# The two dense cross attentions of an eight-layer kernel, written anew with half batches in four lanes

## The diff under test

Both dense layers call a new function. A unit is now half a batch; four units (two batches) make a turn, 16 turns, and every unit has a lane of two banks. Each engine runs one slot per unit, and a slot holds one step of units of up to five ages. The score products take 32 rows: partitions 32g to 32g+31 hold the queries of heads 4g to 4g+3, the keys are spread only over these four heads (128 rows by 4 by 77), and the spreading is one VectorE instruction that reads the projection in PSUM. The means and inverse deviations of the 32 batches are made ahead of the pipeline in two portions (4 and 28 batches), and ScalarE takes a batch's two columns out of a table.

```diff
@@ -1274,6 +1274,312 @@
+def half_pipeline(eng, ages, slot):
+    def numbers(i):
+        return i, eng.snap(i + 1) if not isinstance(i, int) else i + 1
+    def turn(at, slots=UNITS):
+        for s in range(slots):
+            age = []
+            for j in range(ages):
+                n = at((s - j) // UNITS)
+                q = (s - j) % UNITS
+                age.append((q, q // 2, q % 2, n) if n else None)
+            slot(age)
+    known = lambda i: numbers(i) if 0 <= i < TURNS else None
+    for i in range(2):
+        turn(lambda d: known(i + d))
+    with eng.Fori(2, TURNS) as i:
+        held = {0: numbers(i), -1: numbers(i - 1)}
+        turn(lambda d: held[d])
+    turn(lambda d: known(TURNS + d), ages - 1)
+def wait_earlier(eng, sem, turns):
+    if not isinstance(turns, int) or turns > 0:
+        eng.wait_ge(sem, turns)
+DENSE_AGES = 5
+def dense_attention(nc, a, k, ps, w):
...
+        table, stat, mv, ve, rstd = (m.sb(n, s) for n, s in (("table", [128, B, 2]), ("stat", [128, B, 6]), ("mv", [128, B, 2]),
+                                                             ("ve", [128, B]), ("rstd", [128, B])))
+        cmask = m.sb("cmask", [128, 4])
+        scal, xn, xnT, ctxT = (m.lanes(n, s, n=PAIRS) for n, s in (("scal", [128, 2]), ("xn", [128, 128]), ("xnT", [128, 128]),
+                                                                  ("ctxT", [128, S2])))
+        qT, kbd, vx, o, oT, yb = (m.lanes(n, s, n=PAIRS) for n, s in (
+            ("qT", [128, 128]), ("kbd", [128, 4, S2]), ("vx", [S2, XH, XD + 1]), ("o", [128, XH, XD]), ("oT", [128, 128]), ("yb", [128, 128])))
+        probs, pT = m.lanes("probs", [128, HG, S2]), m.lanes("pT", [S2, HG, 128])
+        nm, rd = m.lanes("nm", [128, HG]), m.lanes("rd", [128, HG])
...
+        def score_view(l):
+            return ps[:, 2 * l:2 * l + 2, 0:4 * S2].rearrange("p x (j s) -> p x j s", s=S2)
+        def sum_view(l):
+            return ps[:, 2 * l, 0:HG * (XD + 1)].rearrange("p (h d) -> p h d", d=XD + 1)
...
+                def scores(l, p, h, n):
+                    pe.wait_ge(q_ready[p], n[1])
+                    pe.wait_ge(kbd_ready[p], n[1])
+                    pe.wait_ge(v_ready[p], n[1])
+                    if h == 1:
+                        wait_earlier(pe, yb_ready[p], n[0])
+                    pe.sem_inc(passed, 1)
+                    for x in range(2):
+                        g = 2 * h + x
+                        last = nc.tensor.matmul(ps[:, 2 * l + x, 0:4 * S2], qT[p][32 * g:32 * g + 32, :],
+                                                kbd[p][32 * g:32 * g + 32, :, :].rearrange("p h s -> p (h s)"), start=True, stop=True)
+                    last.then_inc(s_ps[l], 1)
+                def probs_turn(l, p, h, n):
+                    pe.wait_ge(p_ready[l], n[1])
+                    for j in range(HG):
+                        last = nc.tensor.transpose(ps[0:S2, 2 * l + j // 4, (j % 4) * 128:(j % 4 + 1) * 128], probs[l][:, j, :], k["ident"][:, :])
+                    last.then_inc(pT_ps[l], 1)
...
+                def slot(age):
+                    if age[2]:
+                        project(*age[2])
+                    if age[4]:
+                        values_sum(*age[4])
+                    if age[1]:
+                        x_turn(*age[1])
+                    if age[3]:
+                        probs_turn(*age[3])
+                    if age[4]:
+                        out_turn(*age[4])
+                    if age[2]:
+                        scores(*age[2])
+                    if age[4]:
+                        out_project(*age[4])
+
+                half_pipeline(pe, DENSE_AGES, slot)
...
+                def statistics(b0, b1):
+                    for b in range(b0, b1):
+                        nc.vector.bn_stats(stat[:, b, :], k["x"][:, b, :]).then_inc(stats_ready, 1)
+                    dve.wait_ge(stats_ready, b1)
+                    for b in range(b0, b1):
+                        last = nc.vector.bn_aggr(mv[:, b, :], stat[:, b, :])
+                    last.then_inc(moments_ready, 1)
+                def mean_and_scale(j, b0, b1):
+                    dve.wait_ge(powered, j)
+                    nc.vector.tensor_copy(table[:, b0:b1, 0], mv[:, b0:b1, 0])
+                    nc.vector.tensor_copy(table[:, b0:b1, 1], rstd[:, b0:b1]).then_inc(table_ready, 1)
...
+                def spread_keys(l, p, h, n):
+                    if h == 0:
+                        dve.wait_ge(qkv_ps[p], n[1])
+                        for i in range(2):
+                            wait_earlier(dve, s_ps[l + i], n[0])
+                        nc.vector.scalar_tensor_tensor(out=kbd[p][:, :, :], in0=bc(ps[:, 2 * l, 128:128 + S2], 1, 4), scalar=w["bk"][:, 0:1],
+                                                       in1=bc(cmask[:, :], 2, S2), op0=ALU.add, op1=ALU.mult).then_inc(kbd_ready[p], 1)
...
+                def largest(l, p, h, n):
+                    dve.wait_ge(s_ps[l], n[1])
+                    nc.vector.tensor_reduce(nm[l][:, :].rearrange("p (x j) -> p x j", x=2), score_view(l), AX.X, ALU.max).then_inc(max_ready[l], 1)
+
+                def less_largest(l, p, h, n):
+                    wait_earlier(dve, pT_ps[l], n[0])
+                    dve.wait_ge(max_ready[l], n[1])
+                    nc.vector.tensor_tensor(probs[l][:, :, :].rearrange("p (x j) s -> p x j s", x=2), score_view(l),
+                                            bc(nm[l][:, :].rearrange("p (x j) -> p x j", x=2), 3, S2), ALU.subtract).then_inc(sub_ready[l], 1)
...
+                def slot(age):
+                    if age[1]:
+                        add_biases_q(*age[1])
+                    if age[4]:
+                        add_to_stream(*age[4])
+                    if age[0]:
+                        normalise(*age[0])
+                    if age[1]:
+                        add_biases_v(*age[1])
+                    if age[3]:
+                        inverse_sums(*age[3])
+                        outputs(*age[3])
+                    if age[1]:
+                        largest(*age[1])
+                        less_largest(*age[1])
+                    if age[3]:
+                        add_out_bias(*age[3])
+                    if age[0]:
+                        spread_keys(*age[0])
+
+                statistics(0, 4)
+                for p in range(PAIRS):
+                    nc.vector.memset(vx[p][:, :, XD:XD + 1], 1.0)
+                nc.vector.tensor_reduce(cmask[:, :], k["headmask"][:, :].rearrange("p (g j) -> p j g", g=4), AX.X, ALU.add).then_inc(made, 1)
+                dve.wait_ge(made, 1)
+                nc.vector.tensor_scalar(cmask[:, :], cmask[:, :], scale, None, ALU.mult).then_inc(made, 1)
+                mean_and_scale(1, 0, 4)
+                statistics(4, B)
+                mean_and_scale(2, 4, B)
+                dve.wait_ge(made, 2)
+                dve.sem_inc(passed, 1)
+                half_pipeline(dve, DENSE_AGES, slot)
...
+                def take_columns(l, p, h, n):
+                    if h == 0:
+                        act.wait_ge(table_ready, 1 if isinstance(n[0], int) and n[0] < 2 else 2)
+                        wait_earlier(act, xn_ready[p], n[0])
+                        act.sem_inc(passed, 1)
+                        nc.scalar.copy(scal[p][:, :], cols(table, n[0] * PAIRS + p)).then_inc(scal_ready[p], 1)
...
+                def slot(age):
+                    if age[4]:
+                        oT_copy(*age[4])
+                    if age[0]:
+                        take_columns(*age[0])
+                    if age[3]:
+                        pT_copy(*age[3])
+                    if age[2]:
+                        exponent(*age[2])
+                    if age[0]:
+                        xT_copy(*age[0])
+
+                half_pipeline(act, DENSE_AGES, slot)
...
+                def inverse_deviations(j, b0, b1):
+                    pool.wait_ge(moments_ready, j)
+                    nc.gpsimd.tensor_tensor(ve[:, b0:b1], mv[:, b0:b1, 1], bc(k["eps"][:, 0], 1, b1 - b0), ALU.add).then_inc(eps_added, 1)
+                    pool.wait_ge(eps_added, j)
+                    nc.gpsimd.tensor_tensor(rstd[:, b0:b1], ve[:, b0:b1], bc(k["minus_half"][:, 0], 1, b1 - b0), ALU.pow).then_inc(powered, 1)
+
+                inverse_deviations(1, 0, 4)
+                inverse_deviations(2, 4, B)
...
@@ -2514,7 +2820,7 @@
                 normalise_all(nc, k, ps)
                 local_transformer(nc, a, k, ps)
         if 3 in PHASES:
-            cross_attention(nc, a, k, ps, "dense", {"phase": "p3", "Wq": k["L1_Wq"], "Wk": k["L1_Wk"], "Wv": k["L1_Wv"], "Wo": k["L1_We"],
+            dense_attention(nc, a, k, ps, {"phase": "p3", "Wq": k["L1_Wq"], "Wk": k["L1_Wk"], "Wv": k["L1_Wv"], "Wo": k["L1_We"],
                                                     "bq": k["c_L1_bq"], "bk": k["c_L1_bk"], "bv": k["r_L1_bv"], "bo": k["r_L1_bo"]})
         with ExitStack() as moe:
@@ -2531,7 +2837,7 @@
```

(143 more changed lines are left out.)

## The computation

```python
def _L1_xattn_ref(Q, K, V, Wq, bq, Wk, bk, Wv, bv, We, be):
    q = (Q @ Wq + bq).reshape(B, L, H, E)
    k = (K @ Wk + bk).reshape(B, S, H, E)
    v = (V @ Wv + bv).reshape(B, S, H, E)
    scores = jnp.einsum('blhe,bshe->bhls', q, k)
    A = jax.nn.softmax(scale * scores, axis=-1)
    out = jnp.einsum('bhls,bshd->blhd', A, v).reshape(B, L, H * E)
    return out @ We + be
...
x = x + _L1_xattn_ref(_layernorm(x, axis=-1), ctx_1024, ctx_1024, L1_xattn_Wq, ...)
x = x + _L1_ffn_ref(_layernorm(x, axis=-1), ...)
x = x + _L2_xattn_ref(_layernorm(x, axis=-1), ctx_1024, ctx_1024, L2_xattn_Wq, ...)
```

## Baseline

| what | value |
|---|---|
| time of the kernel, median of 3 | 7436.12 us |
| time of the profiled execution | 7436.82 us |
| its span in the trace | 7435.0 us |
| TensorE, VectorE, ScalarE, GpSimd busy over the span | 80%, 71%, 46%, 40% |
| third layer, first statistics to the end of its TensorE work | from 4673.76 to about 5023 us |
| fifth layer, the same | from 5155.44 to about 5504 us |
| busy in 5200 to 5300 us: TensorE, VectorE, ScalarE, GpSimd | 93.80, 53.39, 38.64, 28.34 us |
| granted TensorE clock there, as a share of full speed | 0.92 |
| granted clock in 5140 to 5160 us, 5160 to 5180 us | 0.50, 0.67 |
| one GpSimd power of 128x4 (line 2052), mean | 1.010 us |

### Its profile

The page is one execution under the profiler, slowest core; times in us unless marked ns, Lnnn a source line. Parts: engine busy times, 40 slices in busy tenths (PEclk is TensorE's granted clock), DMA queues, the critical chain, the costliest instruction groups (busy, mean ns, idle before and its releaser), DMA issues. The chain is left out here.

```text
span 7435.0 us, 186867 instructions
## 1 busy us (share of the span) xinstructions
PE 5945.3 (80%) x77007; PEld 4053.6 (55%) x77007; DVE 5290.0 (71%) x10243; ACT 3434.7 (46%) x5918; POOL 2989.4 (40%) x2146
## 2 busy tenths in 40 slices
PE   4665789899889888988898988892989977676765
PEld 1222466566556656655665665782876655454553
DVE  5888788688778868877886887557532247777774
ACT  3555455455445545545554554331333334444442
POOL 4776334343334433433443443221210036666660
PEclk7555899999999999999999999885889987777777
DMA  1000222221222222222121221000000000000000
GB/s 40 2 2 1 56 55 53 55 54 51 52 56 55 56 52 55 54 54 54 52 56 52 55 55 47 0 0 23 0 0 0 0 0 1 0 0 0 0 0 11
DMA packets 205827, 225.14 MB, mean 30 GB/s; under 512 B 94574, under 2 KB 113220, under 8 KB 205380
## 3 DMA queue, kind: packets, MB, share of 16 engines
q1 hardware_dynamic: 205636, 222.45, 11.5%
HBM read 28.79 MB, written 2.10 MB: 4 GB/s over the span
## 5 line engine op out<-in xcount | busy, mean ns | idle before, releaser
L1225 POOL TENSOR_TENSOR p_sq<-p_qn,p_tabB 128x512 f32<-128x512 f32 x768 | 1356.8, 1787 | 1997.8 <-DVE p_qn L914 1997.8
L715 PE MATMUL ps<-p_wqkv,p_zT 128*128 128x512 f32 x1536 | 778.4, 631 | 2.5 <-ACT p_zT L1087 2.5
L892 DVE TENSOR_REDUCE p_ss<-p_sq 128x16 f32<-128x1024 f32 x384 | 468.5, 1220 | 394.4 <-ACT p_sq L1103 394.4
L1103 ACT ACTIVATE p_sq<-ps 128x1024 f32<-128x1024 f32 x384 | 392.8, 1023 | 644.1 <-PE ps L715 644.1
L1384 PE MATMUL ps<-p_prod,k_ident 128*128 128x308 f32 x1280 | 450.9, 511 | 215.6 <-POOL p_prod L1964 215.4
L780 PE MATMUL ps<-p_wo,p_oT 128*128 128x128 f32 x3072 | 388.3, 280 | 147.2 <-ACT p_oT L1130 147.2
L914 DVE TENSOR_TENSOR p_qn<-ps,p_rn 128x1024 f32<-128x1024 f32 x384 | 470.1, 1224 | 13.2
L1384 PEld LDWEIGHTS ps<-p_prod,k_ident 128*128 128x128 f32 x1280 | 286.8, 232 | 353.1 <-POOL p_prod L1964 242.1
L487 POOL TENSOR_TENSOR p_ring<-p_featT,p_proj 128x308 f32<-128x308 f32 x512 | 449.0, 909 | 73.6 <-ACT p_proj L443 28.6
L920 DVE TENSOR_TENSOR p_rope<-p_qn,p_tabA 128x1024 f32<-128x1024 f32 x384 | 475.4, 1238 | 0.4
L927 DVE TENSOR_TENSOR p_rope<-p_rope,p_sq 128x1024 f32<-128x1024 f32 x384 | 466.7, 1215 | 0.5
(11 more groups left out here) (359 smaller groups left out, 13133.5 us busy)
## 6 DMA issues: line engine op xcount, KB each, us to landing
p_vwin<-p_vx SPq DMA_DIRECT2D x1152, 130.0 KB
p_vwin<-p_vx SPq DMA_DIRECT2D x384, 65.0 KB
p_wqkv<-in_L_ffn_Wqkv_dram SPq DMA_DIRECT2D x18, 512.0 KB
p_fz<-k_z SPq DMA_DIRECT2D x48, 128.0 KB
p_fz<-k_z SPq DMA_DIRECT2D x48, 127.0 KB
p_wo<-in_L_ffn_Wo_dram SPq DMA_DIRECT2D x6, 512.0 KB
k_moe_w<-in_L_ffn_W_dram SPq DMA_DIRECT2D x1, 2048.0 KB
out_dram<-k_x SPq DMA_DIRECT2D x1, 2048.0 KB
```

The source lines that it names most:

```text
L715: last = nc.tensor.matmul(ps[:, 2 * l + j, :], zT[p][:, :], wqkv[:, j, h, :], start=True, stop=True)
L892: nc.vector.tensor_reduce(ss[l][:, :], sq[l][:, :, :], AX.X, ALU.add).then_inc(norm[l], 1)
L1225: last = nc.gpsimd.tensor_tensor(out[:, :, :, half * H2:(half + 1) * H2], qn[l][:, :, :, (1 - half) * H2:(2 - half) * H2], bc(tabB[:, :, h ...
```

## Expected

The prediction took TensorE to bound both dense layers: 7436 us before, minus 58 for shorter batches, minus 16 for finer filling and draining, plus 34 for work ahead, gives 7396 us, range 7350 to 7442.

## On the chip

Run time went up by 4.8%.

The changed kernel takes 7792.59 us (7790.75 to 7795.98), against 7435.25 us: a ratio of 1.0479, 95% interval 1.0461 to 1.0497. That is 357 us more.

What follows compares the result with a forecast made beforehand.

Steps and rivals of the forecast that it cites:

- TensorE sets the pace in the dense layers: Both dense layers: a batch costs 10.0 us, 9.0 of it TensorE work, with 64 batches in play.
- 9.1 us per batch: Dense layers after the change: 8.0 us of TensorE work plus 1.1 of waits per batch, gaining 58 us over 64 batches.
- Side by side on different rows, 1.0 us less per batch: Dense score products on 32 rows run beside each other, cutting TensorE work per batch from 9.0 to 8.0 us.
- Waits of 1.1 us per batch: TensorE waits on latency between scores and transposition and behind it, in slots without projections: 1.1 us per batch.
- Finer filling and draining, 16 us gained for both layers: Filling and draining the dense layers' pipeline in finer units gains about 16 us.
- Work ahead of the pipeline, 34 us for both layers: Statistics, aggregations and a 4.7 us power before the first normalisation: about 19 us in place of 2 per layer.
- The strongest other side, 7455 us: 32-row products don't overlap or shape switching eats it, waits stay: 7455 us; no own chance, 0.15 for slower overall.
- the cold start: The work ahead of the dense layers' pipeline leaves TensorE cold; no separate size given.

## Afterwards

### Why the prediction was wrong

The prediction said 7396 us, faster; the kernel took 7793 us.

**TensorE sets the pace in the dense layers: right.** In the steady part after the change it is busy for 100 of 100 us. This is why its clock goes straight into the time.

**The term that failed: 9.1 us per batch, all of it at the clock of the kernel before.** The sum took durations at the granted clock of before, 0.88 over these layers, for a mix of products that no longer was the same. After the change the clock was 0.50 for both layers and a batch took 15.35 us in place of 10.0. This is the main cause of the outcome: with the score products put back on 128 rows, all other instructions kept (such a product sums the scores of four groups of heads, which the reference doesn't do), the kernel took 7484.8 us and the clock was 0.91 in the steady part, so 308 of the 357 us come with the 32-row products. They do it by the rows: on 32 rows without overlap, streaming the same columns as on 128, the clock stayed at 0.50 (7925.5 us), on 64 rows at 0.51 (7906.2 us). An idle start wasn't the reason: the run on 128 rows had the same one, and with TensorE warmed at the start of each layer the full clock was lost some 8 us after the last of the extra 128-row products (7759.5 us, one run). Nor was it the change of the array's shape alone: with a 128-row product added before each 32-row one the shape changed as often, and the clock rose to 0.8 to 0.9 (7646.5 us). Nor was it numbers that are zero: 96 of the 128 rows of a score product hold zeros in the kernel before, at a clock of 0.92 in its steady part. By which measure the chip weighs the rows stays open.

The page "TensorE: Matmul & The Clock Gate" of the Trainium skill, Part 1, says that the gate follows how busy TensorE has been, and lists the lower clock for idle or cold, the full one for busy. This trace disagrees where busy is read as the busy share: 100% busy, clock 0.50.

**Side by side on different rows, 1.0 us less per batch: right in kind, too large.** The two products of a half batch take 1.40 us at the low clock on different rows, against 2.42 us when both take the same rows. At the full clock, in the run warmed at the start, they gave way to the next product after 0.72 us, where those of 128 rows took 1.04 us. That is 0.64 us per batch, or 41 us for 64 batches.

The page "TensorEngine Tiling (Array Packing)" of the Trainium skill, Theoretical Speedup, gives up to fourfold for 32 rows. With two products side by side these rows show 1.4 at the full clock and 1.7 at the low one.

**Waits of 1.1 us per batch: too large.** In the changed kernel TensorE doesn't wait at all in the steady part (busy for 100 of 100 us). With the score products on 128 rows it was idle for 3.0 of 100 us, in which 640 instructions passed; at 66 instructions a batch that is 0.3 us of the 10.3 us that a batch took (an estimate).

**Finer filling and draining, 16 us gained for both layers: put in without a reason, and about right.** An estimate: a layer less the time up to its first product and less 32 batches leaves 23 us before (349.4, 2.9 and 32 times 10.1, as 654 instructions pass in 100 us) and 13 us in the new pipeline with 128 rows (358.8, 16.2 and 32 times 10.3), so 21 us for both.

**Work ahead of the pipeline, 34 us for both layers: somewhat too large.** From the first statistics to the first product it was 16.2 us (4672.20 to 4688.43) against 2.9 us, so 27 us for both. The power over 28 columns took 4.80 us where 4.7 was estimated.

**Not in the sum at all: 24 us in the sampled attention**, 1203.9 in place of 1179.6 us. With the old code and 32 rows it took 1178.1 us, with the new code and 128 rows 1210.3 us, and in every kernel with the new code 1203.6 us or more. So it comes with the new code and not with the rows or the clock of the dense layers.

**The strongest other side, 7455 us**, was an overlap that fails or is eaten by the change of shape. It was the wrong worry: the overlap came and the clock went, of which the prediction named only the cold start. Without the overlap and with the clock granted (the run on 128 rows) the kernel took 7484.8 us, 30 us above that sum, and the sampled attention took 31 us more there. With the 41 us of the overlap at the full clock taken off, an estimate gives 7444 us: even with the clock kept the change would have gained nothing.

### What to carry to other kernels

Where TensorE bounds a stage, a price per product holds only at the granted clock of the row that it was read from. A change that puts products on fewer rows can take that clock away, so forecast both levels. Here the 96 rows of zeros in each score product looked like waste; leaving them out cost the old pipeline 124 us, and adding useless 128-row products made the new one 146 us faster. Look at the granted clock of a stage before its instructions: when TensorE is busy for 100% of it at 0.50, the clock is what to mend.

### What the runs showed of the hardware that was not expected

- The low clock can last as long as the work: 515 us in each of two layers, with TensorE busy for 100 of 100 us in the steady part.
- Score products on 32 or on 64 rows left it at 0.50 to 0.53, those on 128 rows at 0.91, with equal columns and no overlap in all three.
- Rows of zeros count as rows: the score products of the kernel before have 96 of them in 128, and its clock was 0.92.
- The pipeline around the products counts too: with the same 32-row products the old one had 0.65 and 0.68, the new one 0.50. Which trait does it is open.
- A function that isn't touched became 24 to 31 us slower with new code ahead of it in the program; why is not shown.
